# Causal attention with its two score streams in the two row halves of TensorE, and raw outputs divided later

## The chip, the core and the metric

The kernel runs on one core of a Trainium2 chip. The time is device microseconds (us) of that core for one execution of the whole program. Runs of the kernel before agree within 0.03%.

## What is computed

Two layers on x of shape (2, 2048, 256), all in float32: attention and a ternary feed-forward block (FFN), then a state-space block and a mixture of experts. Only the attention and the hand-over from it to the FFN are touched.

```python
x = x + _L0_attn_ref(_layernorm(x), qkv_w, qkv_b, out_w, out_b)   # changed here
x = x + _L0_ffn_ref(_layernorm(x), w_up, w_down)
x = x + _L1_attn_ref(_layernorm(x), ...)
x = x + _L1_ffn_ref(_layernorm(x), ...)

def _L0_attn_ref(x, qkv_w, qkv_b, out_w, out_b):        # b, s, d = 2, 2048, 256; h, hd = 16, 16
    qkv = (x @ qkv_w + qkv_b).reshape(b, s, 3, h, hd)
    q, k, v = (qkv[:, :, 0], qkv[:, :, 1], qkv[:, :, 2])
    logits = jnp.einsum('bqhd,bkhd->bhqk', q, k)
    logits = jnp.where(causal_mask, -jnp.inf, logits) * scale
    att = jax.nn.softmax(logits, axis=-1)
    out = jnp.einsum('bhqk,bkhd->bqhd', att, v).reshape(b, s, d)
    return out @ out_w + out_b
```

## The kernel before

The program is five phases, one after the other, with a barrier between them: QKV projection (`phase_qkv`), attention (`phase_attention`), FFN (`phase_ffn`), state space, experts. Every engine's instructions are written out by hand in the order in which they run; semaphores alone join the engines. Nothing is scheduled by a planner.

Attention goes over 32 heads (2 batches of 16). Queries and keys are kept as stacks of three parts of 16 rows (high times high, high times low, low times high: three products in one contraction of 48 rows), so that fp32r products have fp32 accuracy. Each head is worked through twice, in tiles of 128 by up to 512, 40 tiles for each pass:

- The stream for the maxima, M: `scores_for_max` writes queries x keys into one of three banks of `ps_m` (96 rows of contraction, half of them zero), on the diagonal a second matmul with `mask_bf` adds the causal mask (L702), and VectorE's `maximum` (L595) takes the row maximum.
- The row maxima of 4 query tiles at a time are reduced (`chunk`), transposed on TensorE (`turn`, L711), split into a high and a low part (`high` on ScalarE, `low` on VectorE) and put into rows 96 and 97 of the query stack by two DMAs each (`load_mrow`, L521), so 8 such DMAs per head.
- The stream for the scores, S: `scores` (L719) writes keys x queries into one of three banks of `ps_s`, with 128 rows of contraction, of which two subtract the maximum. Diagonal tiles get a mask matmul (L723). ScalarE's `exp` (L659) turns a tile into `probs`.
- The product with V, called PV below: after every 4 tiles (a group, 10 per head) `times_v` (L735) multiplies them by V, four 32-column tiles side by side in the array, in fp32. V has a column of ones, which gives the softmax sum.
- Of each 512 queries, ScalarE's `copy_o` takes the result out of `ps_o`, `sums` (L748) adds the four parts and transposes them with 4 fp32 matmuls, and once per head VectorE divides (`reciprocals`, `normalise`).

M runs one head ahead of S. TensorE takes its instructions strictly in turn (S, M, S, M, S, M, PV, S, M, ...), so a wait of either stream holds back both. `scores` of tile t waits until `exp` of tile t-3 is done, and `scores_for_max` likewise for its maximum; `exp` waits for the PV two groups back, because `probs` holds 8 tiles. The loop over heads is a hardware loop of three heads per pass. SyncE's queue carries, per head, 6 loads of 128 KB for the stacks and the 8 small DMAs.

The FFN takes attention chunk by chunk (8 chunks of 512 tokens): SyncE stages it with a DMA (`stage`), TensorE transposes it (`turn_attention`), and ScalarE and VectorE split it into `ath` and `atl` out of PSUM.

Of the kernel before, what the change touches and what calls it, by code (L numbers as in the profile page):

```python
# [7 lines left out]
F32 = mybir.dt.float32  # L8
FR = mybir.dt.float32r
# [19 lines left out]
C_MASK_QK = 128  # L29
C_MASK_KQ = 256  # L30
C_SEL = 512
SELW = 18
C_NEG_TAU = 536
C_TAU_MASK = 540
C_STEP = 572
C_SAME_S = 604
C_SAME_G = 620
C_UPPER = 628
C_LEFT = 756
C_LIMITS = 764  # L40
C_TILE = 780
C_END = 820


def host_constants():
# [4 lines left out]
    c[:, C_MASK_QK:C_MASK_QK + P] = np.where(i[None, :] > i[:, None], MASKED, 0)  # L50
    c[:, C_MASK_KQ:C_MASK_KQ + P] = MASKED
    c[:, C_MASK_KQ + P:C_MASK_KQ + 2 * P] = np.where(i[:, None] > i[None, :], MASKED, 0)
    for j in range(HD + 1):
        c[i % 32 == j, C_SEL + j] = 1
# [163 lines left out]
def phase_qkv(nc, top, g):  # L218


    with ExitStack() as ctx:
# [38 lines left out]
        with nc.Block() as block:  # L260
# [29 lines left out]
            def _(dve):  # L290
# [51 lines left out]
                dve.tensor_copy(g.ident_bf[:, :], g.const[:, C_IDENT:C_IDENT + P]).then_inc(const_bf, 1)  # L342
                dve.tensor_copy(g.mask_bf[:, :], g.const[:, C_MASK_QK:C_MASK_QK + 3 * P]).then_inc(const_bf, 1)
# [80 lines left out]
TILES_OF = [(c, kt, 0 if kt < c * TPC + 2 else CT // 2) for c in range(4) for kt in range((c + 1) * TPC)]  # L424

MAXES = [(i, c, min(CT, (i + 1) * P - c * CT)) for i in range(SEQ // P) for c in range(i // TPC + 1)]
NT = len(TILES_OF)
assert NT == len(MAXES) and NT % TPC == 0

GROUPS = NT // TPC  # L430
CHUNK_END = [(c + 1) * (c + 2) // 2 - 1 for c in range(4)]

CHUNK_MAX_AT = {CHUNK_END[c] + 1: c for c in range(4)}
TURN_AT = {3: 0, 4: 1, 7: 2, GROUPS: 3}
O_AT = {CHUNK_END[c] + 1: c for c in range(4)}
SUMS_AT = {5: 0, 6: 1, 8: 2, GROUPS + 1: 3}
NORMALISE_AT = 2


PER_MAX = 2  # L440
HEADS = BATCH * H
STACK = 3 * HD
MROW = 96
SCALE = HD ** -0.5


def batch_head(n):
    return n // H, n % H


def phase_attention(nc, top, g):
# [5 lines left out]
    with ExitStack() as ctx:  # L457
# [3 lines left out]
        q_st = [sb(f"q_stack{u}", [P, SEQ], FR) for u in range(3)]  # L461
        k_st = [sb(f"k_stack{u}", [P, SEQ], FR) for u in range(3)]
        v_st = [sb(f"v_stack{u}", [P, SEQ // P, 32]) for u in range(3)]
        probs = sb("probs", [P, 2 * TPC, CT])
        maxes = sb("maxes", [P, SEQ // P, 4])
        mx = sb("mx", [P, SEQ // P])
        mh = sb("mh", [TPC, 4, P], FR)
        ml = sb("ml", [TPC, 4, P], FR)
        o_sb = sb("o_sb", [P, 2, CT])
        rden = sb("rden", [P, SEQ // P, 1])  # L470
        ones = sb("att_ones", [1, CT])
        onesr = sb("att_onesr", [1, 1, CT], FR)
# [23 lines left out]
        p_ready = sem("p_ready")  # L496
        pv_done = sem("pv_done")
        o_copied = sem("o_copied")
        fin_ps = sem("fin_ps")
        fin_used = sem("fin_used")  # L500

        def upto(n, per, k):

            return max(n * per + k, 0) if isinstance(n, int) else n * per + k


        def load_stacks(sp, n, u, done):
            sp.wait_ge(s_ps, done * NT + START)
            b, h = batch_head(n)
# [1831 lines left out]
```

## Time and profile before

| | us |
|---|---|
| median of 3 runs | 3000.65 (3000.34 to 3001.04) |
| the profiled execution, its own time | 2995.15 |
| its span, first to last instruction | 2992.9 |
| first matmul of attention | 144.35 |
| first score tile of the S stream | 167.45 |
| last M tile | 1302.6 |
| last PV starts | 1331.9 |
| first DMA of the FFN | 1337.9 |

The profile is of one execution. Busy times of TensorE overlap, since a matmul is counted until its modelled end, so the distance from one start to the next is the price of one, not its duration. Idle time is put down to what ended it. The granted clock is 1.00 at 2.4 GHz and 0.50 at 1.2 GHz.

### The profile page before, as it was taken

The page shows a single profiled execution, that of the slowest core. Times are in us where ns is not written, and L with a number is a line of the kernel's source. Part 1 is how long each engine was busy: PE and PEld are TensorE (multiplying, and loading weights), DVE is VectorE, ACT ScalarE, POOL GpSimd, SP SyncE. Part 2 cuts the span into 40 slices and gives each one's busy share as a digit, 9 for nine tenths or more (in the row PEclk, how much of TensorE's full clock was granted, in tenths as well). Part 3 has the DMA queues.
Part 4 walks back from the last instruction along what each step waited for, and adds up shares of the span by engine and source line. Part 5 has one row for each costly group of instructions (what it writes and reads, how often), then busy time and mean ns, then how long its engine had stood idle before and what let it go on. Part 6 is the DMA issues. An engine that isn't in the chain of part 4 may idle for free. (4 is left out here: it accounts for less than half of the span.)

```text
span 2992.9 us, 57536 instructions
## 1 busy us (share of the span) xinstructions
PE 2648.5 (88%) x17048; PEld 1967.6 (66%) x17048; DVE 1863.1 (62%) x3330; ACT 1468.1 (49%) x2810; POOL 471.2 (16%) x417
## 2 busy tenths in 40 slices
PE   6699999999999999985786488859999999999999
PEld 5555555555555555544674274848899999999988
DVE  5576666666666666636765456454666666666664
ACT  3356666666666666653443111123566666666632
POOL 0100000000000000003766417254000000000062
PEclk9789999999999999997797689679999999999999
DMA  4511111111111111110000200423355555555541
GB/s 158 162 23 23 22 22 22 22 22 22 22 22 22 22 22 22 22 34 29 14 14 7 28 0 0 176 76 113 119 183 184 182 183 183 183 183 183 187 147 60
DMA packets 149179, 233.85 MB, mean 78 GB/s; under 512 B 14278, under 2 KB 94336, under 8 KB 145816
## 3 DMA queue, kind: packets, MB, share of 16 engines
q1 hardware_dynamic: 132264, 205.23, 23.8%
q0 software_dynamic: 6144, 16.79, 1.8%
q10 hardware_dynamic: 10608, 10.23, 1.0%
q14 instruction: 129, 1.06, 0.1%
q8 instruction: 34, 0.56, 0.1%
HBM read 171.32 MB, written 49.81 MB: 74 GB/s over the span
## 5 line engine op out<-in xcount | busy, mean ns | idle before, releaser
L595 DVE TENSOR_REDUCE maxes<-ps_m 128x1 f32<-128x512 f32 (+3 forms) x1280 | 732.6, 601 | 383.9 <-PE ps_m L702 196.7
L659 ACT ACTIVATE probs<-ps_s 128x512 f32<-128x512 f32 (+1 forms) x1280 | 644.5, 549 | 446.9 <-PE ps_s L719 217.0
L719 PE MATMUL ps_s<-q_stack,k_stack 128*128 128x512 f32 (+1 forms) x1280 | 550.2, 433 | 4.9 <-ACT probs L659 4.7
L699 PE MATMUL ps_m<-k_stack,q_stack 96*128 96x512 f32 (+3 forms) x1280 | 513.7, 405 | 25.5 <-DMA k_stack<-q_k_hi 25.1
L719 PEld LDWEIGHTS ps_s<-q_stack,k_stack 128*128 128x128 f32 x1280 | 245.9, 193 | 295.9 <-ACT probs L659 254.6
L735 PE MATMUL ps_o<-probs,v_stack 128*32 128x512 f32 (+1 forms) x2560 | 339.3, 562 | 0.5 <-ACT probs L659 0.5
L148 PE MATMUL ex_ps_y<-moe_dnh,moe_hh 128*128 128x256 f32 x880 | 257.7, 293 | 48.9 <-DVE moe_hl L2023 48.6
L699 PEld LDWEIGHTS ps_m<-k_stack,q_stack 96*128 96x128 f32 x1280 | 253.5, 198 | 49.6 <-issue 25.3
L2139 ACT ACTIVATE moe_silu<-ex_ps_g 128x512 f32<-128x512 f32 (+1 forms) x259 | 137.2, 530 | 296.5 <-PE ex_ps_u L150 179.8
L149 PE MATMUL ex_ps_y<-moe_dnl,moe_hh 128*128 128x256 f32 x880 | 249.3, 283 | 0.0
L150 PE MATMUL ex_ps_y<-moe_dnh,moe_hl 128*128 128x256 f32 x880 | 249.3, 283 | 0.0
L148 PE MATMUL ex_ps_g<-moe_xth,moe_uph 128*128 128x256 f32 (+3 forms) x752 | 231.9, 308 | 14.0 <-DVE moe_h L2073 11.5
L149 PE MATMUL ex_ps_g<-moe_xtl,moe_uph 128*128 128x256 f32 (+3 forms) x752 | 226.1, 301 | 0.0
L150 PE MATMUL ex_ps_g<-moe_xth,moe_upl 128*128 128x256 f32 (+3 forms) x752 | 225.2, 299 | 0.0
L2073 DVE TENSOR_TENSOR moe_h<-moe_silu,ex_ps_u 128x256 f32<-128x256 f32 (+1 forms) x212 | 134.7, 636 | 122.4 <-ACT moe_silu L2139 121.0
L148 PEld LDWEIGHTS ex_ps_y<-moe_dnh,moe_hh 128*128 128x128 f32 x880 | 168.7, 192 | 57.8 <-issue 50.6
L148 PE MATMUL ex_ps_u<-moe_xth,moe_uph 128*128 128x256 f32 (+1 forms) x658 | 198.0, 301 | 0.0
L149 PE MATMUL ex_ps_u<-moe_xtl,moe_uph 128*128 128x256 f32 (+1 forms) x658 | 197.2, 300 | 0.0
L150 PE MATMUL ex_ps_u<-moe_xth,moe_upl 128*128 128x256 f32 (+1 forms) x658 | 196.6, 299 | 0.0
L2014 POOL DMA_INDIRECT v<-slots_out,slot x64 | 66.1, 1033 | 811.7 <-DMA slots_out<-moe_y 792.5
L570 POOL COPY v_stack<-v 128x256 f32 (+1 forms) x32 | 19.7, 618 | 1083.2 <-PE ps_o L735 1083.2
L2028 DVE TENSOR_TENSOR moe_upl<-moe_up,moe_uph 128x1024 fp32r<-128x1024 f32 (+1 forms) x160 | 182.9, 1143 | 7.4 <-ACT moe_uph L2122 7.3
(246 smaller groups left out, 5223.7 us busy)
## 6 DMA issues: line engine op xcount, KB each, us to landing
moe_up<-in_w_up SPq DMA_DIRECT2D x123, 512.0 KB, 5.8
moe_dn<-in_w_down SPq DMA_DIRECT2D x41, 896.0 KB
moe_up<-in_w_up SPq DMA_DIRECT2D x41, 362.0 KB, 4.1
slots_in<-moe_zero SPq DMA_DIRECT2D x39, 256.0 KB, 2.0
moe_rows<-slots_in SPq DMA_DIRECT2D x39, 256.0 KB, 6.5
slots_out<-moe_y ACTq DMA_DIRECT2D x39, 256.0 KB, 4.3
q_k_hi<-qkh SPq DMA_DIRECT2D x8, 1024.0 KB, 4.2
q_k_lo<-qkl SPq DMA_DIRECT2D x8, 1024.0 KB, 6.4
```

Of the source, the lines that this page charges most:

```text
L148: pe.matmul(out, wh, xh, start=start, stop=False)
L149: pe.matmul(out, wh, xl, start=False, stop=False)
L150: return pe.matmul(out, wl, xh, start=False, stop=stop)
L595: dve.reduce_max(maxes[:, i, c:c + 1], ps_m[:, (u + x) % 3, 0:w], AX.X).then_inc(max_used, PER_MAX)
L659: act.activation(probs[:, t % (2 * TPC), q0:], ps_s[:, (u + t) % 3, q0:], ACT.Exp, scale=SCALE)\
L699: mm = pe.matmul(ps_m[:, (u + x) % 3, 0:w], q_st[u][0:MROW, i * P:(i + 1) * P], k_st[u][0:MROW, c * CT:c * CT + w], start=True, stop=not d ...
L719: mm = pe.matmul(out[:, q0:], k_st[u][:, kt * P:(kt + 1) * P], q_st[u][:, c * CT + q0:(c + 1) * CT], start=True, stop=diag < 0)
L735: mm = pe.matmul(ps_o[r:r + 32, q0:], v_st[u][:, kt, :], probs[:, t % (2 * TPC), q0:], start=kt < TPC, stop=kt >= c * TPC, tile_position=( ...
L2014: pool.indirect_dma_start(out=picked[:, t % N_PICKED, n, :], out_offset=None, in_=slots_out, in_offset=bass.IndirectOffsetOnAxis(ap=slot[: ...
L2028: dve.tensor_tensor(upl[:, :, piece_cols(p)], up32[:, :, piece_cols(p)], uph[:, :, piece_cols(p)].bitcast(F32), ALU.subtract).then_inc(up_ ...
L2073: dve.tensor_tensor(bank_view(h32, r, n, ms), bank_view(silu, r, n, ms), ups, ALU.mult)\
L2139: act.activation(bank_view(silu, r, n, ms), bank_view(ps_g, r, n, ms), ACT.Silu)\
```

## The change

Attention is rewritten; the other phases change only where they meet it.

- Row halves. A head's stacks stand twice in SBUF: M reads rows 0 to 47 and S reads rows 64 to 113 (48 rows and the two of the maximum). In the built program M, its mask matmuls and nothing else have a tile of 64 rows by 128 columns at row 0, and S has one at row 64; before, both used all 128 rows. The stacks are loaded twice, so 12 loads of 128 KB per head where there were 6, and no zeroing of the stacks is needed.
- Masks. M's mask is now two bf16 matmuls of 64 rows (`mask_for_max`), issued after the S tile. S has no mask matmul: diagonal tiles start at the first query that can see the key tile (widths 512, 384, 256, 128), and GpSimd zeroes the triangle of `probs` with `affine_select` on 128 x 128, 16 per head, before PV may read it (`p_causal`).
- Order of tiles. `SLOT_TILES` gives each of the four column tiles of a PV its own run of key tiles: 10 rounds per head, called r0 to r9, and the 16 diagonal tiles fill rounds r6 to r9. `MAX_COLS` takes the 16 diagonal tiles of M first, 384, 256, 128 and then 512 wide. S runs `LAG` = 52 tiles behind M (before, 40), so the narrow tiles of both streams meet.
- Maxima. One reduction, one transpose, one `high` and one `low` per head, and 2 row DMAs per head instead of 8. S of a head cannot start before they have landed.
- Sums and division. All of V's unused columns are ones. `ps_o` has two banks. `copy_a` and `copy_b` copy it, and a DMA stores it raw (`o_dump`). The four summing matmuls, the reciprocal and the division per head are gone. Per 8 heads, class `Unnormalised` loads the sums, inverts them on VectorE, stores them, loads outputs and inverses in 4 units, and GpSimd adds and multiplies them into `att_t`, which is transposed already. The last 8 heads are done at the start of the FFN.
- FFN. No staging and no `turn_attention`; `ath` and `atl` read `att_t` in SBUF.
- The head loop is written out (32 heads, no hardware loop).

```diff
-                    mm = pe.matmul(ps_m[:, (u + x) % 3, 0:w], q_st[u][0:MROW, i * P:(i + 1) * P],
-                                   k_st[u][0:MROW, c * CT:c * CT + w], start=True, stop=not diagonal)
+                    mm = pe.matmul(ps_m[:, m % BANKS, 0:w], q_st[n % 2][0:STACK, i * P:(i + 1) * P],
+                                   k_st[n % 2][0:STACK, c * CT:c * CT + w], start=True, stop=x >= DIAGONAL)
...
+                def scores(n, s):
+                    t = n * NT + s
+                    c, kt, q0 = score_tile(s)
+                    if s == 0:
+                        pe.wait_ge(mrow_in, (n + 1) * 32 + START)
+                        pe.wait_ge(b_in[n % 2], (n // 2 + 1) * LOADS + START)
+                    if t >= BANKS:
+                        pe.wait_ge(p_ready, t - BANKS + 1 + START)
+                    pe.matmul(ps_s[:, t % BANKS, q0:], k_st[n % 2][ROWS:ROWS + HEIGHT, kt * P:(kt + 1) * P],
+                              q_st[n % 2][ROWS:ROWS + HEIGHT, c * CT + q0:(c + 1) * CT], start=True, stop=True)\
+                      .then_inc(s_ps, 1)
...
+                    pe.wait_ge(p_ready, n * NT + (r + 1) * TPC + START)
+                    if r >= 6:
+                        pe.wait_ge(p_causal, n * 4 * TPC + (r - 5) * TPC + START)
...
+                for k in range(LAG + HEADS * NT + TPC):
+                    n, x, t = k // NT, k % NT, k - LAG
+                    r = t // TPC - 1
+                    if t % TPC == TPC - 1 and 0 <= r < HEADS * NROUND:
+                        times_v(r // NROUND, r % NROUND)
+                    if x == 0 and n < HEADS:
+                        pe.wait_ge(a_in[n % 2], (n // 2 + 1) * LOADS + START)
+                    if x == TURN_BEFORE and 1 <= n <= HEADS:
+                        turn(n - 1)
+                    if n < HEADS:
+                        scores_for_max(n, x)
+                    if 0 <= t < HEADS * NT:
+                        scores(t // NT, t % NT)
+                    if n < HEADS and x < DIAGONAL:
+                        mask_for_max(n, x)
...
+                        if kt >= c * TPC:
+                            diag = probs[:, s % (2 * TPC), q0:q0 + P]
+                            pool.wait_ge(p_ready, n * NT + s + 1 + START)
+                            pool.affine_select(diag, diag, [[1, P]], ALU.is_ge, zero, base=0, channel_multiplier=-1)\
+                                .then_inc(p_causal, 1)
```

Where TensorE stood in a group of four tiles before: S (L719) and M (L699) in turn, mask matmuls (L702, L723), PV (L735) and the sums of an earlier chunk (L748).

```order
L735 MATMUL ps_o<-probs,v_stack 32x512 x4
L719 MATMUL ps_s<-q_stack,k_stack 128x512
L699 MATMUL ps_m<-k_stack,q_stack 128x384
L702 MATMUL ps_m<-mask_bf,ident_bf 128x128
L748 MATMUL ps_f<-const,o_sb 128x18 x4
L719 MATMUL ps_s<-q_stack,k_stack 128x512
L723 MATMUL ps_s<-mask_bf,ident_bf 128x128
L699 MATMUL ps_m<-k_stack,q_stack 128x512
```

TensorE now, where M goes over from the full tiles of one head to the narrow ones of the next; L746 is M, L772 is S, L789 is PV, L754 M's mask.

```order
L746 MATMUL ps_m<-k_stack,q_stack 128x512
L772 MATMUL ps_s<-q_stack,k_stack 128x512
L789 MATMUL ps_o<-probs,v_stack 32x512 x4
L746 MATMUL ps_m<-k_stack,q_stack 128x512
L772 MATMUL ps_s<-q_stack,k_stack 128x512
L746 MATMUL ps_m<-k_stack,q_stack 128x384
L772 MATMUL ps_s<-q_stack,k_stack 128x384
L754 MATMUL ps_m<-half_bf 128x128 x2
```

The sums and S's masks are gone, M comes ahead of S, and the masks of M are gathered into 16 tiles in a row.

GpSimd before, in the head loop: one copy of V per head (L570), and register and wait instructions.

```order
L570 COPY v_stack<-v 128x16x16
L567 ISA
L570 ISA [waits pv_done]
L570 ISA
L570 COPY v_stack<-v 128x16x16
```

GpSimd now, over three heads, one of which also divides a unit of an earlier 8 heads (L523, L525).

```order
L644 COPY v_stack<-v 128x16x16 [waits pv_done]
L657 AFFINE_SELECT probs<-probs 128x128 [waits p_ready] x16
L523 TENSOR_TENSOR att<-att_unit 128x512 [waits att_raw_unit_in0]
L525 TENSOR_TENSOR att<-att,att_unit 128x512 [waits att_raw_unit_sum]
L644 COPY v_stack<-v 128x16x16 [waits pv_done]
L657 AFFINE_SELECT probs<-probs 128x128 [waits p_ready] x16
```

GpSimd now stands between `exp` and PV in four of ten rounds.

SyncE's queue now, for one head, from the end of a head's M stream; before, the two row DMAs (L521) had no load ahead of them but once per head.

```order
L582 DMA q_stack<-q_k_hi 16x2048 [waits max_ps]
L583 DMA k_stack<-q_k_hi 16x2048
L582 DMA q_stack<-q_k_hi 16x2048
L583 DMA k_stack<-q_k_lo 16x2048
L582 DMA q_stack<-q_k_lo 16x2048
L583 DMA k_stack<-q_k_hi 16x2048
L607 DMA o_dump<-o_sb 64x512 [waits o_copied]
L611 DMA q_stack<-mh 1x16x128 [waits m_lo]
L611 DMA q_stack<-ml 1x16x128
```

Six loads and a store now stand ahead of the two row DMAs for which S waits.

## Rows read from the trace of the kernel before

**Rows 1.** By stretch: length, busy PE, PEld, DVE, ACT, POOL; clock, DMA share, GB/s.
```profile
200.00:1200.00 1000.00, 995.71 (x6224) 547.83 (x6224) 657.28 (x1365) 611.03 (x1310) 11.21 (x28) 1.00 0.15 23
1303.00:1333.00 30.00, 28.65 (x179) 13.24 (x178) 1.82 (x5) 21.79 (x46) 0.00 (x0) 1.00 0.01 2
```

**Rows 2.** Score tiles, 200 to 1200 us: line, operation, xcount | busy, mean ns | idle before.
```profile
L719 PE MATMUL ps_s<-q_stack,k_stack 128*128 128x512 f32 (+1 forms) x1092 | 470.5, 432 | 4.1 <-ACT probs L659 4.1
```

**Rows 3.** Timeline of TensorE, steady state: start, length, instruction.
```profile
599.76 0.40 PE L719 MATMUL ps_s<-q_stack,k_stack 128*128 128x512 f32 x1
600.00 0.40 PE L699 MATMUL ps_m<-k_stack,q_stack 96*128 96x512 f32 x1
...
600.80 1.07 PE L735 MATMUL ps_o<-probs,v_stack 128*32 128x512 f32 x8
601.79 0.50 PE L719 MATMUL ps_s<-q_stack,k_stack 128*128 128x512 f32 x1
...
602.38 1.02 PE L748 MATMUL ps_f<-const,o_sb 128*128 128x18 f32 x8
603.25 0.48 PE L719 MATMUL ps_s<-q_stack,k_stack 128*128 128x512 f32 x1
```

**Rows 4.** Timeline there: three tiles in a row on ScalarE and on VectorE.
```profile
599.85 1.54 ACT L659 ACTIVATE probs<-ps_s 128x512 f32<-128x512 f32 x3
...
600.18 1.86 DVE L595 TENSOR_REDUCE maxes<-ps_m 128x1 f32<-128x512 f32 x3
```

**Rows 5.** Timeline of TensorE, last head, S alone: three PVs.
```profile
1312.28 1.05 PE L735 MATMUL ps_o<-probs,v_stack 128*32 128x512 f32 x8
...
1315.03 1.07 PE L735 MATMUL ps_o<-probs,v_stack 128*32 128x512 f32 x8
...
1317.67 1.07 PE L735 MATMUL ps_o<-probs,v_stack 128*32 128x512 f32 x8
```

**Rows 6.** GpSimd's groups over the whole span.
```profile
L902 POOL TENSOR_TENSOR ffn_h<-ffn_h 128x512 f32<-128x512 f32 x64 | 79.3, 1240 | 99.7 <-DVE ffn_hl L921 99.7
...
L1418 POOL TENSOR_TENSOR carry_c<-carry,c_b 128x32 f32 x32 | 20.5, 658 | 62.6 <-SPq L1406 62.3 <-issue 0.3
...
L889 POOL MEMSET ffn_ones<- 128x128 f32 x1 | 0.2, 204 | 104.0 <-POOLq L115 104.0
```

**Rows 7.** SyncE issuing row DMAs and loads, steady state.
```profile
600.28 0.59 SPq L521 DMA_DIRECT2D q_stack<-mh  x1
...
613.08 0.79 SPq L515 DMA_DIRECT2D q_stack<-q_k_hi  x2
...
615.58 0.36 SPq L515 DMA_DIRECT2D k_stack<-q_k_hi  x1
```

**Rows 8.** DMA issues: KB each, median us from issue to landing.
```profile
gate<-in_gate_t SPq DMA_DIRECT2D x1, 8.0 KB, 1.8
```

**Rows 9.** Timeline, attention's start: first M and first S.
```profile
144.35 0.45 PE L699 MATMUL ps_m<-k_stack,q_stack 96*128 96x128 f32 x1 [25.13 <-DMA k_stack<-q_k_hi]
...
167.45 0.78 PE L719 MATMUL ps_s<-q_stack,k_stack 128*128 128x512 f32 x1
```

**Rows 10.** Attention's start by stretch, columns as in rows 1.
```profile
155.00:168.00 13.00, 12.94 (x30) 6.96 (x30) 12.61 (x26) 1.82 (x3) 0.00 (x0) 0.50 0.01 2
172.00:180.00 8.00, 8.00 (x48) 4.28 (x47) 5.80 (x12) 5.54 (x12) 0.00 (x0) 0.99 0.66 99
```

**Rows 11.** Timeline of TensorE, M at the lower clock.
```profile
171.05 0.78 PE L699 MATMUL ps_m<-k_stack,q_stack 96*128 96x512 f32 x1
171.62 0.33 PE L702 MATMUL ps_m<-mask_bf,ident_bf 128*128 128x128 bf16 x1
```

**Rows 12.** Timeline of TensorE in the FFN: a chunk of attention transposed.
```profile
1343.44 1.97 PE L1075 MATMUL ffn_ps_t<-const,att_st 128*128 128x128 f32 x8 [8.70 <-DMA att_st<-att]
...
1470.81 1.06 PE L1075 MATMUL ffn_ps_t<-const,att_st 128*128 128x128 f32 x8 [0.66 <-DVE ffn_tl L975]
1471.71 0.95 PE L1110 MATMUL ffn_ps_r<-ffn_ones,ffn_h 128*128 128x1 f32 x8
```

More of the change, by code:

```diff
@@ L49, in host_constants @@
     c[:, C_IDENT:C_IDENT + P] = np.eye(P)
[L50 to L54, printed above, removed]
+    for half in range(2):
+        row = half * HALF + i[:HALF]
+        c[:HALF, C_HALF + half * P:][:, :P] = row[:, None] == i[None, :]
+        c[:HALF, C_HALF + (2 + half) * P:][:, :P] = np.where(i[None, :] > row[:, None], MASKED, 0)
     tau, s = i // NSTATE, i % NSTATE
@@ L547, in _ @@
[L547 to L556 removed]
+                          .then_inc(one_rows, 16)
@@ L558, in _ @@
+                sp.wait_ge(mrow_in, HEADS * 32 + START)
+                for bank in range(2):
+                    sp.wait_ge(dumped[bank], HEADS * 16 + START)
             @block.gpsimd
@@ new lines, in copy_a @@
+                def copy_a(n):
+                    act.wait_ge(pv_done, (n + 1) * NROUND + START)
+                    if n:
+                        act.wait_ge(dumped[0], n * 16 + START)
+                    act.activation(o_sb[:, 0, :], ps_o[:, 0, :], ACT.Copy).then_inc(o_copied, 1)
+                act.wait_ge(init, 3 + START)
+                high(0)
+                for n in range(HEADS):
+                    for s in range(NT):
+                        exp(n, s)
+                        if s == 3 and n:
+                            copy_a(n - 1)
+                        if s == 28:
+                            copy_b(n)
+                        if s == NT - 12 + TURN_BEFORE and n + 1 < HEADS:
+                            high(n + 1)
@@ new lines, in mask_for_max, with turn @@
+                def mask_for_max(n, x):
+                    w = MAX_COLS[x][2]
+                    for half in range(2):
+                        mm = pe.matmul(ps_m[:, (n * NT + x) % BANKS, w - P:w], g.half_bf[:, half * P:(half + 1) * P],
+                                       g.half_bf[:, (2 + half) * P:(3 + half) * P], start=False, stop=half == 1)
+                    mm.then_inc(max_ps, 1)
+                def turn(n):
+                    pe.wait_ge(chunk_max, n + 1 + START)
+                    if n:
+                        pe.wait_ge(m_lo, n + START)
+                    pe.transpose(turned, mx[:, :], g.const[:, C_IDENT:C_IDENT + P]).then_inc(m_turned, 1)
@@ L829, in phase_ffn @@
         hl = sb("ffn_hl", [P, KF, CT], FR)
+        units = [spare[:, half * 4:half * 4 + 4, :].bitcast(F32) for spare in (hh, hl) for half in range(2)]
         below = g.v[:, 0:KD * FF // D, :].rearrange("p t n -> p (t n)")
```

546 lines of the change are left out of this document (255 added, 291 removed).

## The prediction

> **What bounds the kernel now.** I read the busy times by stretch first. From 200 to 1200 us TensorE is busy 995.71 of 1000 us, VectorE 657, ScalarE 611, GpSimd 11, and the clock stands at 1.00 [rows 1]. So attention is bound by TensorE, and what others do is hidden. The groups give the pace: 1092 score tiles in 1000 us, 40 per head, is **36.6 us per head** [rows 2].
>
> The timeline of TensorE splits that. S and M follow each other at 0.24 us (599.76, 600.00). From the start of that pair to the S after the PV is 2.03 us, with two pairs and a PV in it; the PV alone holds 0.99 us (600.80 to 601.79). Two more pairs make a full group of four tiles: 2.03 + 4 x 0.24 = 3.0 us, 30 us for ten. A block of sums holds 0.87 us (602.38 to 603.25), four per head 3.5 us [rows 3]. What is left, 36.6 - 30 - 3.5 = 3.1 us, goes to 32 mask matmuls, about 0.1 us each.
>
> The floors beneath are read from three tiles in a row: ScalarE 1.54 us, 0.5 per tile, VectorE 1.86 us, 0.62 per tile [rows 4]. Four tiles are 2.0 and 2.5 us. A third floor is the hand-over. In the last head S runs alone, TensorE and ScalarE both have time over, and still PVs start 2.75 and 2.64 us apart [rows 5]: three banks do not cover a PV of 1 us together with the way from a freed bank to a filled one. M has three banks too.
>
> **The change, part by part.** The attention of before is 144.35 to 167.45 us M alone (23.1 us), then 31 joint heads (1135.6 us to 1303), then 30.0 us of S alone [rows 1, 9]: 1188.7 us.
>
> *Row halves.* If M and S stream at once, four pairs cost 4 x 0.24 instead of 8 x 0.24, and TensorE needs 2.03 us for a full round. Then it no longer bounds: VectorE's 2.5 and the hand-over's 2.7 do. I take 2.7, since it contains the same banks and the same PV. No row shows two row halves at once; nearest is PV, whose four column tiles of 512 columns, each in two instructions, share 0.99 us [rows 3]. The bounds are no overlap (0.48 us per pair) and full overlap (0.24). The Trainium skill, TensorE: Matmul & The Clock Gate, Part 3 on packing small matmuls, gives 3.07 times for four row tiles, not 4; by it a pair would be about 0.31 us (estimate), a round 2.3 us, and the sum would stand, as 2.7 is above it.
>
> *Full rounds.* r0 to r5 have 512 columns everywhere: 6 x 2.7 = 16.2 us. Beside r9's short PV lie the first four tiles of S and four wide masked tiles of M: VectorE's 2.5 or a bit more, 2.7 us.
>
> *Narrow rounds.* While PVs r6, r7, r8 are due, both streams have tiles of 384, 256 and 128. Here nothing is bound by throughput but by a chain: the last `exp` of a round, GpSimd's `affine_select` behind it, PV, the next S, its `exp`. With 0.4 us for GpSimd, PVs of 1.0, 0.75 and 0.5 us (by columns from 0.99), about 0.65 us for S until its `exp` may start, and the rest of the `exp`s, I put 2.6, 2.3 and 2.0 us: 6.9 us.
>
> *GpSimd.* 16 `affine_select` of 128 x 128 per head, of a kind that no row has. Nearest are a memset of the same size, 0.20 us, an add of 128 x 512, 1.24 us, a quarter of which is 0.31, and an add of 32 columns that takes 0.66 [rows 6]. I take 0.4; the bounds are 0.2 and 0.66, and beyond them stands a rival. The rounds r6 to r9 last 2.6 + 2.3 + 2.0 + 2.7 = 9.6 us, so GpSimd hides behind them up to 0.6 each. Its copy of V and up to two 512-column operations per head (1.24 each) lie in the 16 us of full rounds, with only its own queue behind them.
>
> *SyncE and the maximum rows.* S of the next head waits for two row DMAs. Ahead of them now stand six loads, 2.9 us (613.08 to 615.94), and a store; the row DMAs issue in 0.6 us each [rows 7], and a small DMA lands in 1.8 us [rows 8]. The queue starts with M's last tile. The transpose comes four tiles later, behind the PV of r6; `high` and `low` end at about 4.3 us, so the loads are through by then. Then 0.6 + 1.8 makes 6.7 to 7.1 us, and TensorE comes to that S after about 6.5 (the narrow rounds). Wait 0.2 to 1, I take 0.8. Behind the waiting S stands M, so VectorE dries up too. Loading twice doubles 768 KB per head in 27 us; DMAs are busy 0.15 of the time now [rows 1], so that is hidden.
>
> *Sum per head:* 16.2 + 2.7 + 6.9 + 0.8 = **26.6 us**. Check from the other side: the last head of before took 30.0 us alone [rows 1], with four blocks of sums of 0.87; 26.5 without them.
>
> *Attention as a whole.* M alone now lasts 52 tiles: 23.1 plus twelve narrow ones of VectorE (about 0.48, 0.35, 0.21, four of each), 27.3 us. Joint are 1228 tiles, 30.7 heads: 816.6 us. S alone at the end: twelve narrow tiles 6.9 and a head of about 25.6, 32.5 us. Together 876.4 instead of 1188.7: **-312 us**.
>
> *Ends.* The stacks need no zeroing, but `one_rows` comes behind twelve loads of about 0.4 us: first M near 140, -4 us (bounds -8 and +2). At the end, a store and its landing replace sums and division: 0.
>
> *FFN.* Transposes of attention go: 1.97 us at the low clock, 0.90 in the loop (1470.81 to 1471.71), eight of them, and the wait of 8.70 us for the first staging [rows 12], of which the weights' load hides most. Against it: six loads of sums ahead of the weights (about 3 us), and the last 8 heads' division on GpSimd while VectorE now reads two SBUF inputs. -5 us, bounds -12 and +10.
>
> Total -312 - 4 - 5 = -321 on the profiled execution's 2995.15: 2674. The median of the runs is 5.5 us above that execution, so **2680 us**. Masks of M (two halves, 16 more bf16 matmuls) are in the narrow rounds and cost nothing while TensorE has 0.5 us over per round; without overlap they cost 0.05 each.
>
> **The rivals.**
>
> *The halves do not overlap* (the change does not do what it says). For it: no row shows it. Against: PV's column tiles do. TensorE stays the bound: 36.6 - 3.5 sums - 1.6 for S's masks - 0.4 for narrower S - 1.3 for narrower PVs + 0.8 for the second half masks = 30.6, and GpSimd in four rounds and the row wait now fall on the bound, +1.4: 32 us. 30.7 x 32 + 59.8 = 1042, -147 - 9: **2845 us**.
>
> *GpSimd binds r6 to r9.* From 0.6 us per `affine_select` a head is 16.2 + 0.8 + 16 times its price; 0.9 gives 31.4 and **2827 us**. For it: small operations on GpSimd can take 0.66 [rows 6].
>
> *GpSimd makes it slower.* The same formula passes 36.6 us at 1.2 us each. At 1.8 us a head takes 45.8 and the kernel **3270 us**. For it: `probs` holds two rounds only, so nothing buffers it. Against: 1.2 us is what GpSimd needs for 512 columns with two inputs [rows 6], and this has 128 and one. The Trainium skill, GPSIMD Engine Reference, section 3.1, says data-dependent branching costs about 12 cycles per element, which at its 1.2 GHz is 1.3 us for 128 (estimate), just past that point; no row here shows such an operation; the adds, 1.24 us for 512 columns, are 2.9 of those cycles per column where the page has 2.6 [rows 6].
>
> *The clock falls.* M alone, at VectorE's pace, ran 13 us and more at 0.50, and only with S beside it did 0.99 come [rows 10]. If both streams in half the rows left the clock at 1.2 GHz, a tile of 512 holds 0.43 us or more (171.05 to 171.62 to its mask [rows 11]) and PV 2.0 (the transpose block doubles likewise, 1.97 to 0.9 [rows 12]): full rounds 3.9, a head about 38.7, **3050 us**. Against: S alone at the end of before stood at 1.00 with ScalarE and TensorE waiting for each other [rows 1].
>
> **How the numbers follow.** The forecast with its bounds (per head 24.5 to 29.5, GpSimd up to 0.6 us, ends and FFN) runs from 2610 to 2770: 58%. No overlap 15%, 2800 to 2880. GpSimd from 0.6 to 1.2 us, 15%, 2700 to 2920, mostly below 2880. GpSimd beyond 1.2: 7%. Low clock: 5%. To leave out no more than 2 in 10 the range goes from 2610 to 2880. A measurement tells 0.2%, some 6 us, from no change. Faster is forecast, no overlap and nearly all of the mild GpSimd case: 0.87; within 0.2%: 0.01; slower: the two last, 0.12.
>
> **What would show it.** M and S starting within 0.1 us of each other, and TensorE's busy share of VectorE-bound rounds falling; PVs of r0 to r5 2.6 to 2.8 us apart; `affine_select` rows near 0.4 us and PVs of r6 to r8 waiting for POOL; an S at a head's start waiting for a row DMA by under 1 us; clock 1.00 from shortly after S starts; 40 tiles in 26 to 27 us. Wrong would be: VectorE idle for more than a fifth of a full round, PVs 3 us apart, GpSimd busy without a break in r6 to r9, or long spells at 0.50.

## The result, and the profile of the changed kernel

The changed kernel takes **2874.96 us** (median, 2870.46 to 2881.32) against 3000.85 before: ratio **0.958** (95% interval 0.956 to 0.960). Forecast were 2680, so 126 us were gained and not 321. The time lies within the range of 2610 to 2880 only because that range was stretched to the rivals; the forecast's own bounds ended at 2770. The profiled execution took 2881.32 us, span 2879.5.

A head takes 32.6 us (1105 tiles in 900 us), not 26.6. The stretch below has the columns of [rows 1], the group those of [rows 2]:

```profile
200.00:1100.00 900.00, 794.67 (x5344) 339.35 (x5340) 615.72 (x1167) 549.13 (x1189) 154.41 (x488) 0.81 0.44 69
```

```profile
L711 ACT ACTIVATE probs<-ps_s 128x512 f32<-128x512 f32 (+3 forms) x1105 | 521.0, 534 | 349.5 <-PE ps_s L772 348.8
```

VectorE is busy 616 of 900 us, so it doesn't bind a whole head, and the clock is 0.81 where [rows 1] had 1.00. The clock line of the page (40 slices, tenths of full speed) shows it from the first head to the last; before, it stood at 9 in every slice from 225 us to the last joint head. Here a slice is 72 us:

```profile
PEclk9868888887878777768886888599999999999999
```

**A full round** is what was forecast. TensorE, start and length:

```profile
578.28 1.07 PE L789 MATMUL ps_o<-probs,v_stack 128*32 128x512 f32 x8
579.28 0.50 PE L746 MATMUL ps_m<-k_stack,q_stack 48*128 48x512 f32 x1
579.28 0.50 PE L772 MATMUL ps_s<-q_stack,k_stack 50*128 50x512 f32 x1
...
579.62 0.39 PE L746 MATMUL ps_m<-k_stack,q_stack 48*128 48x512 f32 x1
579.62 0.39 PE L772 MATMUL ps_s<-q_stack,k_stack 50*128 50x512 f32 x1
579.85 0.39 PE L746 MATMUL ps_m<-k_stack,q_stack 48*128 48x512 f32 x1
...
580.56 0.50 PE L746 MATMUL ps_m<-k_stack,q_stack 48*128 48x512 f32 x1 [0.31 <-DVE maxes L674]
...
580.99 1.07 PE L789 MATMUL ps_o<-probs,v_stack 128*32 128x512 f32 x8
```

M and S start together, and the third pair comes 0.23 us after the second (579.62, 579.85): the halves overlap fully, where [rows 3] had 0.24 per single tile. PVs are 2.71 us apart, and the fourth M waits 0.31 us for VectorE.

**A head's first S** is where it goes wrong. SyncE's queue, then TensorE:

```profile
587.93 0.32 SPq L582 DMA_DIRECT2D q_stack<-q_k_hi  x1
...
590.61 0.53 SPq L607 DMA_DIRECT2D o_dump<-o_sb  x1
592.24 0.57 SPq L611 DMA_DIRECT2D q_stack<-mh  x1
592.85 0.60 SPq L611 DMA_DIRECT2D q_stack<-ml  x1
```

```profile
594.95 0.47 PE L746 MATMUL ps_m<-k_stack,q_stack 48*128 48x512 f32 x1
598.30 0.79 PE L772 MATMUL ps_s<-q_stack,k_stack 50*128 50x512 f32 x1 [2.89 <-DMA q_stack<-ml]
...
603.30 1.93 PE L789 MATMUL ps_o<-probs,v_stack 128*32 128x512 f32 x8
```

The row DMAs are issued 4.3 us after the queue's start, as forecast. DMA issues from 200 to 1100 us (KB, median us to landing), some rows; the store of 128 KB is the one of L607:

```profile
q_stack<-q_k_hi SPq DMA_DIRECT2D x112, 128.0 KB, 3.8
q_stack<-q_k_lo SPq DMA_DIRECT2D x56, 128.0 KB, 5.8
o_dump<-o_sb SPq DMA_DIRECT2D x28, 128.0 KB, 6.3
q_stack<-mh SPq DMA_DIRECT2D x28, 8.0 KB, 4.5
q_stack<-ml SPq DMA_DIRECT2D x28, 8.0 KB, 5.1
```

The row DMAs land after 4.5 and 5.1 us, against 1.8 us for the small DMA of [rows 8]. TensorE starts nothing from 594.95 to 598.30. The S that ends the wait holds 0.79 us where it held 0.50, and PV 1.93 instead of 1.07: TensorE is at 1.2 GHz, and stays there for 7 to 17 us of each head. Such a stretch is called a spell below. The waits over those 900 us (total, times, longest):

```profile
PEld ps_s L772 <- DMA q_stack<-ml: 80.8, 28, 3.5
PE ps_s L772 <- DMA q_stack<-ml: 72.1, 28, 3.2
```

### The profile page after: what moved, and what is told of

It is laid out like the page before. It is cut to its first block and busy times, and to the rows that moved or that the text cites. A ratio compares the mean times of both kernels' runs of the same rounds, so it can differ in the third digit from the quotient of the medians.

```text
span 2879.5 us, 46423 instructions
## 1 busy us (share of the span) xinstructions
PE 2416.4 (84%) x15864; PEld 1723.2 (60%) x15864; DVE 1801.2 (63%) x3073; ACT 1389.0 (48%) x2650; POOL 641.9 (22%) x950
## 5 line engine op out<-in xcount | busy, mean ns | idle before, releaser
L674 DVE TENSOR_REDUCE maxes<-ps_m 128x1 f32<-128x512 f32 (+3 forms) x1280 | 703.6, 603 | 315.7 <-PE ps_m L754 177.9
L711 ACT ACTIVATE probs<-ps_s 128x512 f32<-128x512 f32 (+3 forms) x1280 | 604.2, 534 | 407.4 <-PE ps_s L772 405.9
L746 PE MATMUL ps_m<-k_stack,q_stack 48*128 48x512 f32 (+3 forms) x1280 | 570.6, 514 | 64.6 <-DVE maxes L674 31.6
L772 PE MATMUL ps_s<-q_stack,k_stack 50*128 50x512 f32 (+3 forms) x1280 | 538.9, 503 | 77.0 <-DMA q_stack<-ml 76.0
L746 PEld LDWEIGHTS ps_m<-k_stack,q_stack 48*128 48x128 f32 x1280 | 270.0, 226 | 467.9 <-DVE maxes L674 423.0
L789 PE MATMUL ps_o<-probs,v_stack 128*32 128x512 f32 (+3 forms) x2560 | 369.1, 656 | 1.0 <-POOL probs L657 0.8
L772 PEld LDWEIGHTS ps_s<-q_stack,k_stack 50*128 50x128 f32 x1280 | 261.6, 225 | 114.8 <-DMA q_stack<-ml 85.5
L657 POOL TENSOR_SCALAR_AFFINE_SELECT probs<-probs 128x128 f32<-128x128 f32 x512 | 146.7, 294 | 786.2 <-ACT probs L711 774.7
```

What stands on the lines that cost most here:

```text
L657: pool.affine_select(diag, diag, [[1, P]], ALU.is_ge, zero, base=0, channel_multiplier=-1)\
L674: dve.reduce_max(maxes[:, n % 2, i, c:c + 1], ps_m[:, m % BANKS, 0:w], AX.X).then_inc(max_used, 1)
L711: act.activation(probs[:, t % (2 * TPC), q0:], ps_s[:, t % BANKS, q0:], ACT.Exp, scale=SCALE)\
L746: mm = pe.matmul(ps_m[:, m % BANKS, 0:w], q_st[n % 2][0:STACK, i * P:(i + 1) * P], k_st[n % 2][0:STACK, c * CT:c * CT + w], start=True, st ...
L772: pe.matmul(ps_s[:, t % BANKS, q0:], k_st[n % 2][ROWS:ROWS + HEIGHT, kt * P:(kt + 1) * P], q_st[n % 2][ROWS:ROWS + HEIGHT, c * CT + q0:(c ...
L789: mm = pe.matmul(ps_o[32 * col:32 * col + 32, bank, q0:], v_st[n % 3][:, kt, :], probs[:, (n * NT + r * TPC + col) % (2 * TPC), q0:], star ...
```

## The experiments

Theory A: the row DMAs land late because loads stand ahead of them, TensorE idles 3 us, and the clock falls behind that. Theory B: two streams in half the rows don't hold the clock, wait or no wait. A head's length is given as 40 score tiles on average over the stretch, or from one r0 to the next. In diffs and profile lines three dots stand for lines left out.

### Which part of the 6 us is the wait, and which the clock

**Row DMAs ahead of the loads**

```diff
                 for n in range(1, HEADS + 2):
+                    if n <= HEADS:
+                        sp.wait_ge(m_lo, n + START)
+                        for r, part in ((MROW, mh), (MROW + 1, ml)):
...
                     if n + 1 < HEADS:
                         sp.wait_ge(max_ps, n * NT + START)
                         load_stacks(sp, n + 1, 0, a_in[(n + 1) % 2])
```

> SyncE issues the two row DMAs ahead of the six loads of the next head and of the store, nothing else is changed. Theory A (the row DMAs land 4.5 to 5.1 us after issue because they follow six loads and a store on one queue; TensorE then idles 3 us per head, and behind that the clock stands at 1.2 GHz for 7 to 17 us): the row DMAs land in about 1.8 to 2.2 us and are issued up to 0.5 us earlier, the wait of the first S falls from 2.6 to 2.9 us per head to under 0.5, the clock between 200 and 1200 us rises from 0.77-0.85 to about 1.00, a head takes 26.5 to 27.5 us instead of 32.6, total 2690 to 2730 us. Theory B (two streams in half the rows at VectorE's pace do not hold the clock at 2.4 GHz, wait or no wait): only the wait goes, a head takes 29.5 to 30 us, the clock stays at 0.80 to 0.87, total 2780 to 2800 us.

Measured: 2687.42 us, ratio 0.895 (0.894 to 0.897). DMA issues between 200 and 1000 us (KB, us to landing), the waits, the stretch, and TensorE from one r0 to the next:

```profile
q_stack<-mh SPq DMA_DIRECT2D x31, 8.0 KB, 1.8
q_stack<-ml SPq DMA_DIRECT2D x31, 8.0 KB, 1.9
```

```profile
PE ps_s L772 <- DMA q_stack<-ml: 2.0, 3, 0.8
```

```profile
200.00:1000.00 800.00, 742.95 (x5874) 324.48 (x5871) 668.36 (x1269) 607.08 (x1321) 172.86 (x538) 0.98 0.56 86
```

```profile
913.32 1.07 PE L789 MATMUL ps_o<-probs,v_stack 128*32 128x512 f32 x8
...
939.00 1.07 PE L789 MATMUL ps_o<-probs,v_stack 128*32 128x512 f32 x8
```

The row DMAs land in 1.8 and 1.9 us, where 1.8 was forecast, of the wait 2.0 us are left in 31 heads, the clock is 0.98, and a head takes 26.1 us (1228 tiles in 800 us), 25.7 where no spell falls. One reordered queue gives 187 of the 195 us that were missing. That is A, a little below its own 2690.

**The wait filled with work**

```diff
+                    for _ in range(FILL if x == LAG - NT and n else 0):
+                        pe.matmul(ps_m[:, m % BANKS, 0:w], q_st[n % 2][0:STACK, i * P:(i + 1) * P],
+                                  k_st[n % 2][0:STACK, c * CT:c * CT + w], start=True, stop=True)
```

> The queue of SyncE stays as it is; ahead of the M tile before the first S of a head, TensorE computes that same M tile 14 times more (512 columns each, about 3 us at 2.4 GHz), so that it is busy where it idled. Theory A: the wait of 3 us stays in another form, but the clock does not fall behind it: clock about 1.00, a head 29 to 30 us instead of 32.6, total 2770 to 2800 us. Theory B: the clock falls anyway at some place of the head, the 14 tiles cost 3 us at the least and the wait is not shorter: 32.5 to 34 us per head, total 2870 to 2920 us.

Measured: 2799.68 us, ratio 0.932 (0.930 to 0.934), 29.5 us per head (1083 tiles in 800 us), clock 0.97, `ml` still lands in 5.1 us. The wait's 3 us are still spent, now as products, and yet 3.1 us per head are back. So of the 6.5 us between 32.6 and 26.1 **about half is the wait and half the clock behind it**. B is out as the main cause here. Some spells remain in this run too (0.97 is some 48 of 800 us at 1.2 GHz), one of them right behind a filled wait; what starts them was not tested.

**A distance of 56 tiles**

```diff
-LAG = NT + 12
+LAG = NT + 16
```

> S follows M by 56 tiles instead of 52, so that four wide tiles of M (2.7 us) lie between the row DMAs' issue and the S that waits for them; the order on SyncE stays. Theory A: the DMAs still land 4.5 to 5.1 us after issue, but the wait of S falls from 2.6-2.9 to about 0.3 us, clock 0.95 to 1.00, a head 26.5 to 28 us, total 2690 to 2750 us. Theory B: only the wait goes, a head 29.5 to 30, clock 0.80 to 0.87, total 2780 to 2800 us. A third outcome is that the four M tiles beside the last narrow round of S make that round longer by 0.5 us.

Measured: 2728.34 us (ratio 0.911, 0.907 to 0.915), 27.3 us per head, clock 0.97. No first S waits any more, in line with A, but the row DMAs land in 3.4 us and not in 4.5 to 5.1, so the added distance is not the whole reason. The third outcome came too, as the next run shows.

**Both**: the row DMAs ahead of the loads, and this distance.

```diff
-LAG = NT + 12
+LAG = NT + 16
...
-                        if s == NT - 12 + TURN_BEFORE and n + 1 < HEADS:
+                        if s == 2 * NT - LAG + TURN_BEFORE and n + 1 < HEADS:
```

> The row DMAs first, and a distance of 56 tiles: no wait for a row DMA is left in any head. The row DMAs alone gave 26.06 us per head with one wait of 2 us in total and two short spells at 1.2 GHz, the distance alone 27.3 with a short spell every second head. If those spells come from what is left of the wait, this gives 25.8 to 26.1 us per head and 2683 to 2690 us (four M tiles more before S starts cost 2.5 us, once). If they come from M's wide tiles beside S's narrow ones, it gives 27 us per head and 2715 to 2730 us like the distance alone.

Measured: 2724.57 us (0.908, 0.907 to 0.910), no better than the distance alone and worse than the order alone, as its second outcome had it. A head from r0 to r0 takes 26.6 us (597.51 to 624.12) instead of 25.7, with a spell of 3 to 7 us in most pairs of heads: M's wide tiles now stand beside S's narrow rounds, which take 3.07, 2.40, 2.42 and 2.38 us.

### The clock and the number of rows

**The halves alone**, in the kernel before:

```diff
-MROW = 96
+ROWS = 64
+MROW = ROWS + STACK
...
-                    mm = pe.matmul(out[:, q0:], k_st[u][:, kt * P:(kt + 1) * P], q_st[u][:, c * CT + q0:(c + 1) * CT],
+                    mm = pe.matmul(out[:, q0:], k_st[u][ROWS:MROW + 2, kt * P:(kt + 1) * P],
```

> The kernel before, with the row halves as its only change: stacks loaded twice, M from rows 0 to 47, S from rows 64 to 113; masks of all 128 rows, sums and divisions stay. If a pair of M and S takes 0.24 us instead of 0.48, TensorE has 40 x 0.24 = 9.6 us per head less to do, 27 instead of 36.6 us, and then the hand-over of 2.7 us per full group bounds it: 10 x 2.7 + four blocks of sums of 0.87 = 30.5 us per head, total about 2810 us, clock 1.00. If all 128-row masks and sums break up the overlap, a pair costs 0.3 to 0.4 us there: 33 us, 2890 us. Theory B has the clock below 0.9 here too and 34 us or more per head, 2920 us.

Measured: **3842.79 us**, ratio 1.279 (1.277 to 1.281), far above all three times; of Theory B the low clock and the more than 34 us per head came true, its time did not. The pairs do overlap, TensorE is busy 1000 of 1000 us, and the clock is 0.55:

```profile
604.11 0.62 PE L722 MATMUL ps_s<-q_stack,k_stack 50*128 50x512 f32 x1
604.12 0.62 PE L702 MATMUL ps_m<-k_stack,q_stack 48*128 48x512 f32 x1
```

```profile
200.00:1200.00 1000.00, 1000.00 (x3632) 411.93 (x3630) 397.96 (x794) 375.88 (x765) 6.40 (x16) 0.55 0.19 26
```

So a wait is one way to lose the clock and not the only one. Theory R: it follows how many rows of the array work.

**Zeros left out of the contraction**, nothing overlapping:

```diff
-MROW = 96
+MROW = STACK
...
-                    mm = pe.matmul(ps_m[:, (u + x) % 3, 0:w], q_st[u][0:MROW, i * P:(i + 1) * P],
+                    mm = pe.matmul(ps_m[:, (u + x) % 3, 0:w], q_st[u][0:STACK, i * P:(i + 1) * P],
```

> The kernel before with one change: the rows of zeros are left out of the contraction, so that M has 48 rows instead of 96 and S 50 instead of 128, both in the upper half of the rows, one stack loaded once as before; the same columns, the same masks, the same sums, nothing overlaps. It asks why the halves alone took 3843 us. Theory R (the clock follows how many rows of the array work, so two streams of some 50 rows that run one at a time do not hold 2.4 GHz): TensorE busy without a break and yet at 0.50 to 0.60, some 70 us per head, total 3800 to 4200 us, slower than the halves alone, since nothing overlaps. Theory Q (the halves alone were slow because tiles of 64 and 128 rows follow each other, or because of the second set of loads): no such thing here, clock 1.00, a head 36.6 us, total 3000 us.

Measured: **4264.46 us**, ratio 1.422 (1.419 to 1.424), clock 0.50 from 124 us to the end of attention, TensorE never idle. The 48 and 78 rows of zeros that the kernel before multiplies with (it reads 96 and 128 rows of which 48 and 50 carry data) change no result and no number of columns, but they are worth 1263 us. One thing changes with them: with 48 and 50 rows both streams have tiles of 64 x 128, as in the changed kernel, where the kernel before has tiles of 128 x 128.

**M cut to 48 rows, and to 80**, S at 128 (the diff is of the second; the first has `STACK` in place of 80):

```diff
-                    mm = pe.matmul(ps_m[:, (u + x) % 3, 0:w], q_st[u][0:MROW, i * P:(i + 1) * P],
-                                   k_st[u][0:MROW, c * CT:c * CT + w], start=True, stop=not diagonal)
+                    mm = pe.matmul(ps_m[:, (u + x) % 3, 0:w], q_st[u][0:80, i * P:(i + 1) * P],
+                                   k_st[u][0:80, c * CT:c * CT + w], start=True, stop=not diagonal)
```

> The kernel before with the rows of zeros left out of M alone: 48 rows instead of 96, S keeps its 128. Rows at work are then 88 of 128 on average over a pair instead of 112 before (clock 1.00) and 49 with both cut (clock 0.50). Theory R with a level between 49 and 88: clock 1.00 and 3000 us as before. With a level above 88: the clock falls for parts of each head and the time grows to 3200 to 3800 us. Without R nothing changes: 3000 us; so only a slower time adds to R here.

> The kernel before with M's contraction cut from 96 to 80 rows, all 32 left rows beyond the 48 in use are zeros; S keeps its 128. M then has no tile of 64 rows. If the slowness of M at 48 rows (4417 us, clock 0.50) came from the smaller tile alone: 3000 us, clock 1.00. If the rows count one by one, 104 on average over a pair instead of 112 before: either still 1.00 and 3000 us (level below 104), or a clock below 0.95 and over 3050 us.

Measured: 4416.54 us (1.471, 1.469 to 1.474), clock 0.50; and 3001.6 us (1.000, 0.999 to 1.001), clock 1.00. With 80 rows M still has the full tile of 128 x 128; with 48 it is one of 64 x 128. The first is slower than the run before although its S has all rows. Its timeline has a second cost: M to S are 0.72 us apart where same-sized tiles at that clock are 0.43 apart (605.54 to 605.97 in the run before):

```profile
600.48 0.79 PE L699 MATMUL ps_m<-k_stack,q_stack 48*128 48x512 f32 x1
601.20 0.80 PE L719 MATMUL ps_s<-q_stack,k_stack 128*128 128x512 f32 x1
```

A plain mean of rows (88 against 49) does not order these two runs, so R in that form is not enough. The rival is the tile size: all three runs so far that stood at or near 1.2 GHz with TensorE never idle mix tiles of 64 rows with tiles of 128 (S, the masks or the sums). Whether the change of size, or the gap that it makes, is what keeps the clock low is open.

**The changed kernel padded**: zeros in rows 48 to 63 and 114 to 127, M and S with 64 rows each.

```diff
+                for st in (q_st[0], k_st[0], q_st[1], k_st[1]):
+                    dve.tensor_copy(st[:, :].rearrange("p (c t) -> p c t", t=CT),
...
-                    pe.matmul(ps_s[:, t % BANKS, q0:], k_st[n % 2][ROWS:ROWS + HEIGHT, kt * P:(kt + 1) * P],
+                    pe.matmul(ps_s[:, t % BANKS, q0:], k_st[n % 2][ROWS:P, kt * P:(kt + 1) * P],
```

> The changed kernel (order on SyncE and distance as they are) with rows of zeros in the contractions: M 64 rows instead of 48, S 64 instead of 50, columns and overlap the same. Theory R: with a third more rows at work the clock comes back sooner behind the wait for the row DMAs, or does not fall: 0.9 or more between 200 and 1000 us instead of 0.81, a head 30 to 31.5 instead of 32.6 us, total 2800 to 2850 us (zeroing delays the first loads by some 5 us). If the rows count only by halves, or the wait alone sets how long the clock is low: 32.6 us per head, 2875 to 2885 us.

Measured: 2821.52 us (0.940, 0.939 to 0.942), 30.4 us per head. The wait is still there (64.5 us in 26 times, the longest 3.1), but each spell behind it is 3 to 7 us instead of 7 to 17:

```profile
200.00:1000.00 800.00, 690.99 (x5076) 302.68 (x5072) 587.75 (x1109) 520.91 (x1132) 145.20 (x459) 0.90 0.46 73
```

The end of this run compares the number of rows by itself, since this kernel and the changed one both come to it at 2.4 GHz. In the last head S runs alone; with 64 rows PVs are 2.6 us apart and the clock is 1.00 (1116 to 1147 us), where the changed kernel with 50 rows has 4.07 us and 0.50:

```profile
1128.56 1.07 PE L799 MATMUL ps_o<-probs,v_stack 128*32 128x512 f32 x8
...
1131.16 1.07 PE L799 MATMUL ps_o<-probs,v_stack 128*32 128x512 f32 x8
```

**The halves alone, padded** likewise, by the zeros that stand in the stacks:

```diff
-                    mm = pe.matmul(out[:, q0:], k_st[u][ROWS:MROW + 2, kt * P:(kt + 1) * P],
+                    mm = pe.matmul(out[:, q0:], k_st[u][ROWS:P, kt * P:(kt + 1) * P],
```

> The halves alone (3843 us, clock 0.55 in the joint heads, TensorE never idle), with M and S padded to 64 rows each by the zeros that the stacks already hold; columns, masks and overlap stay. Theory R with rows counted one by one: a pair has 128 rows instead of 98, the clock is at 1.00 for a much larger part, and the time falls to between 2810 (clock 1.00 throughout, 30.5 us per head) and 3500 us. If a stream in one half counts as half whatever its rows, nothing changes: 3840 us.

Measured: 3438.83 us (1.145, 1.143 to 1.147) instead of 3843, clock 0.74 instead of 0.55. Between tiles of the same size, more rows of zeros gave more clock in both padded runs: that part of R stands. It has a limit. In the last head of this run S alone with 64 rows runs at 0.50 all the same, PVs 4.11 us apart (1733.53 to 1737.64), as with 50 rows in the run without padding (4.12); masks and sums of 128 rows stand between its tiles, which the changed kernel does not have.

### The ends, and a better version

**First M before the rows of ones** (on top of the row DMAs first):

```diff
-                pe.wait_ge(one_rows, 64 + START)
...
+                    if t == 0:
+                        pe.wait_ge(one_rows, 64 + START)
```

> As the run with the row DMAs first (2687 us), and TensorE waits for the four DMAs of ones only before the first S instead of before the first M. First M near 138 to 140 us instead of 147, all else the same: 7 to 9 us less, 2679 to 2682 us. If the low clock at the start ends at a fixed place of the work, all of it is kept; if S's first tile waits for something else (loads of rows 64 up), less than 3 us.

Measured: 2669.63 us (0.890, 0.888 to 0.891). First M at 138.31 instead of 147.59. The time is below the 2679 forecast: the two profiled executions differ by the 9 us of the start (2678.90 and 2669.82), the medians by 18, and what the other 9 are was not looked for. This run also shows the end at 1.2 GHz: in the last head, S alone, PVs are 4.07 us apart, in [rows 5] they were 2.7.

**Products at the start** that nobody reads:

```diff
+                for _ in range(6):
+                    pe.matmul(ps_s[:, 0, :], g.const[:, 0:P], g.const[:, 0:CT], start=True, stop=True)
...
+                    if k < LAG:
+                        pe.matmul(ps_s[:, 0, 0:P], g.const[:, 0:P], g.const[:, 0:P], start=True, stop=True)
```

> As the run before, and TensorE computes products of a constant that nobody reads: six of 128 x 512 in fp32 while it waits for the first loads, then one of 128 x 128 after each of the first 52 M tiles. With the clock at 2.4 GHz when S starts, the joint rounds at 1.2 GHz (4.2 us instead of 2.7 each, about five of them, 7 us) are saved: 2672 to 2676 us. If M alone with these products leaves the clock low, M takes 0.86 us per tile instead of VectorE's 0.62 and the time grows by 8 to 12 us: 2688 to 2694 us.

Measured: 2713.21 us (0.903, 0.901 to 0.905), a miss of both numbers. The six wide products brought 2.4 GHz for 10 us; beside M alone it fell back, and every M tile then carried its product at 1.2 GHz: S started at 207.57 instead of 169.40. Here too tiles of 48 and 128 rows alternated.

**Products beside S at the end**, and at both ends (`beside_last` multiplies rows 0 to 47 of the last head into `ps_m`; the lines on `ps_s` are in the second kernel alone):

```diff
+                    if n >= HEADS and t < HEADS * NT:
+                        beside_last(k)
...
+                    if FIRST_BESIDE <= k < LAG:
+                        pe.matmul(ps_s[:, 0, 0:w], k_st[0][ROWS:ROWS + STACK, 0:P],
```

> As the run that starts M earlier (2670 us), and in the last 52 steps, where M has no more tiles, TensorE computes in the upper row half, beside each S tile, a product of the last head's stacks that nobody reads. Theory R (the clock wants rows at work, not only a busy engine): S alone in 50 rows ran at 0.50 from the last M tile on, PVs 4.07 us apart; with the other half at work beside it the clock stays at 1.00, PVs are 2.7 us apart, seven full rounds save 1.37 us each and the rest about 3: 12 us less, 2656 to 2660 us. If the clock falls there for another reason (the engine waits more for ScalarE than before), the added products change nothing: 2668 to 2673 us.

> As the run before, and the same at the start: from M's 21st tile on, beside each M tile a product in rows 64 to 111 that nobody reads, until S starts. Theory R: the clock is at 2.4 GHz when S starts or soon after, the first joint rounds take 2.7 instead of 4.1 us, 4 to 7 us less than the run before: 2650 to 2655 us. If the waits of M for VectorE keep the clock low whatever runs beside it, nothing is gained, or 1 to 3 us are lost: 2657 to 2662 us.

Measured: 2666.77 (0.888, 0.885 to 0.891) and 2665.84 us (0.888, 0.887 to 0.890); neither can be told from the run without, and the first lies above what R forecast (2656 to 2660), the second likewise (2650 to 2655). In the first one's trace the end does what R says: two slow rounds, then 2.4 GHz, and the last head takes 24.3 us from r0 to r9 instead of 33.2.

```profile
986.47 1.94 PE L798 MATMUL ps_o<-probs,v_stack 128*32 128x512 f32 x8
990.54 1.93 PE L798 MATMUL ps_o<-probs,v_stack 128*32 128x512 f32 x8
...
1010.80 0.43 PE L798 MATMUL ps_o<-probs,v_stack 128*32 128x128 f32 x8 [0.82 <-POOL probs L657]
```

That profile gave it back in a spell of 17 us at 334 and in a clock that rose at 187 instead of 178 us.

**Padded as well**: the products beside S at the end, and both streams with 64 rows.

```diff
+                sp.wait_ge(zeroed, 2 + START)
                 load_stacks(sp, 0, 0, a_in[0])
...
-                    mm = pe.matmul(ps_m[:, m % BANKS, 0:w], q_st[n % 2][0:STACK, i * P:(i + 1) * P],
+                    mm = pe.matmul(ps_m[:, m % BANKS, 0:w], q_st[n % 2][0:ROWS, i * P:(i + 1) * P],
```

> Row DMAs first, first M early, products beside the last head's S (2667 us), and both streams padded to 64 rows. Theory R: no spell at 1.2 GHz is left between 200 us and the last PV, a head takes 26.0 us, and the zeroing puts the first M off by 2 to 4 us: 2655 to 2668 us. If padding does not matter once the long waits are gone: 2668 to 2672 us, with one to three spells as before.

Measured: **2660.29 us**, ratio 0.886 (0.885 to 0.888), the fastest median here, 11% below before and 7.5% below the change as it was made. No spell is left in 800 us, and a head takes 25.7 us. That does not show what the padding did: the profiled execution of the run that only starts M early, with 48 and 50 rows, had none either (clock 1.00 from 200 to 970 us), and the unpadded runs with products beside S are too near (2658 to 2675 us) to tell.

```profile
200.00:1000.00 800.00, 740.43 (x5948) 322.67 (x5950) 664.66 (x1260) 613.71 (x1336) 173.58 (x544) 1.00 0.56 86
```

## Why the prediction was wrong, step by step

- **Halves overlap**: right, pairs 0.23 us apart.
- **Full round 2.7**: right (2.71), and VectorE ends the wait in it: four reductions of 0.62 and 0.23 idle.
- **Narrow rounds 2.6, 2.3, 2.0**: measured 2.77, 2.74, 2.19, 0.8 more in sum; the two rounds after them are shorter (2.20 and 2.25 with the row DMAs first, where 2.7 was taken for each). A head from r0 to r0 is 25.7 us there, where the steps without the wait gave 25.8.
- **GpSimd 0.4, bounds 0.2 and 0.66**: 0.29 (x512). Both GpSimd rivals fall. The Trainium skill, GPSIMD Engine Reference, section 3.1, puts data-dependent branching at about 12 cycles per element, from which the prediction had an estimate of 1.3 us for this operation; the trace does not agree with that use of it. The quarter of a 512-column add [rows 6], 0.31, was the better guide.
- **The wait of 0.8, bounds 0.2 and 1: the step that failed.** Issue (4.3 us after the queue's start) and TensorE's arrival (7.0, forecast 6.5) were right. "A small DMA lands in 1.8 us" came from a row with nothing ahead of it [rows 8]. Behind six loads of 128 KB that land in 3.8 to 5.8 us and a store that lands in 6.3, it is 4.5 and 5.1, and the first S starts 3.3 us late (594.95 to 598.30, of which 2.9 count as idle). With 1.8 us the last row DMA, issued at 592.85, would have landed before TensorE came. The prediction named the loads in the queue and costed their issue, not their transfer; that the doubled loads are "hidden" was read from the DMAs' mean busy share (0.15 before, 0.44 now), which says nothing of what a small DMA behind a burst waits for. The Trainium skill, DMA: Bandwidth & Descriptors, Queues, rings and completion order, says that a DMA's semaphore increment lands only after every earlier write of the same DMA engine. By it the row DMAs land no sooner than the loads and the store ahead, and the traces fit that: the store issued at 590.61 and the first row DMA at 592.24 both land near 597 by these medians, and with nothing ahead it is 1.8.
- **Clock 1.00 from shortly after S starts: the second half of the same failure.** The rival "The clock falls" had it as all or nothing, at 5%, held down by S alone staying at 1.00 in [rows 1]. But that S read 128 rows, 78 of them zeros; S with 50 rows alone at the end runs at 0.50, and with 64 at 1.00. The nearest row was not near in what mattered. Its price of a full round at 1.2 GHz, 3.9 us, was near (4.07 in the last head). A wait as a trigger, and the clock's price behind it, stood nowhere. The Trainium skill, TensorE: Matmul & The Clock Gate, HAM oscillation, describes a loop in which each wait for a DMA slows the matmuls behind it; the trace of the changed kernel shows that pattern once per head, and this section, and not the one on packing, was the one to weigh.
- **The ends of attention**: M alone with its wait took 33.4 us (146.57 to 179.94), forecast 27.3; at 1.2 GHz an M tile of 384 columns with its two half masks holds TensorE 0.66 us (146.57 to the next at 147.23), where VectorE's 0.48 had been taken. First M came 6.6 us later than forecast, since the rows of ones wait behind twelve loads. S alone took 43.7 instead of 32.5: the clock.

```profile
146.57 0.66 PE L746 MATMUL ps_m<-k_stack,q_stack 48*128 48x384 f32 x1 [27.66 <-DMA k_stack<-att_onesr]
...
179.94 0.79 PE L772 MATMUL ps_s<-q_stack,k_stack 50*128 50x512 f32 x1 [1.32 <-DMA q_stack<-ml]
...
1177.01 0.49 PE L746 MATMUL ps_m<-k_stack,q_stack 48*128 48x512 f32 x1
...
1187.57 1.93 PE L789 MATMUL ps_o<-probs,v_stack 128*32 128x512 f32 x8
1191.64 1.93 PE L789 MATMUL ps_o<-probs,v_stack 128*32 128x512 f32 x8
...
1220.76 0.66 PE L789 MATMUL ps_o<-probs,v_stack 128*32 128x128 f32 x8 [0.82 <-POOL probs L657]
```

- **FFN and the rest**: from the last PV to the end of the span 1658.7 us, before 1661.0: -2, forecast -5, within its bounds.

The sum: joint heads 997.1 us instead of 816.6 (+180.5), M alone +6.1, first M +6.6, S alone +11.2, the rest +2.7, together 207: from 2674 to 2881 us.

## What to carry to other kernels

Before a small DMA on which the busiest engine waits, put nothing large on its queue: here the order of two lines was worth 187 us, half of it as clock. A wait of TensorE has to be priced with what its clock does behind it, and the number of rows that a matmul reads can be a price too: here cutting zeros out of the contraction, with no other edit, cost 1263 us. Cost a change with the rows of what will stand around it, not with those of the operation alone.

## What the runs showed of the hardware

- TensorE busy without a break can stand at 1.2 GHz for all of attention: 48 and 50 rows per matmul gave 0.50 and 4264 us, 96 and 128 rows, the same columns and data, 1.00 and 3001 us; 80 and 128 rows 1.00; 48 and 128 rows 0.50 and 4417 us. Rows alone do not order these.
- S alone, tiles of 64 x 128 and PV, no 128-row mask between: 0.50 with 50 rows, 1.00 with 64.
- Tiles in the two row halves overlap fully for 512 columns of fp32r: a pair every 0.23 us at 2.4 GHz and every 0.43 at 1.2.
- In the changed kernel a wait of 0.31 us per full round left the clock at 1.00 (579 to 587 us); one of about 3 us, once per head, was followed by 7 to 17 us at 1.2 GHz, and by 3 to 7 us with 64 rows in each half instead of 48 and 50.
- A matmul of 128 rows behind one of 48 started 0.72 us after it at 1.2 GHz, one of the same tile size 0.43.
